# Layer 2 feed-forward hosting a tridiagonal reduction: two steps in one block, the router worked out a step ahead

## The chip, the cores and the metric

One program on one core of a Trainium2 chip. The metric is device time in microseconds (us). TensorE is the matrix engine (PE in the rows, PEld for its weight loads), VectorE is DVE, ScalarE is ACT, GpSimd is POOL.

## The reference, cut to what matters

The whole model has four layers, each with a graph part and a feed-forward part, over x of 32 x 256 rows of 128. The change concerns the feed-forward part of layer 2, a mixture of eight experts of which two are weighted for each row:

```python
def _L2_ffn_ref(x, Wg, bg, W1, b1, W2, b2):
    xf = x.reshape(-1, D)
    gate_logits = xf @ Wg + bg
    top_w, top_i = jax.lax.top_k(gate_logits, TOP_K)
    top_w = jax.nn.softmax(top_w, axis=-1)
    w_dense = jnp.sum(jax.nn.one_hot(top_i, E, dtype=xf.dtype) * top_w[..., None], axis=1)
    out = jnp.zeros_like(xf)
    for e in range(E):
        h = jax.nn.gelu(xf @ W1[e] + b1[e], approximate=False)
        out = out + w_dense[:, e:e + 1] * (h @ W2[e] + b2[e])
...
x = x + _L2_ffn_ref(_layernorm(x, axis=-1), L2_ffn_Wg, L2_ffn_bg, L2_ffn_W1, L2_ffn_b1, L2_ffn_W2, L2_ffn_b2)
```

Layer 3 needs the eigenvectors of a 256 x 256 Laplacian made of adj alone:

```python
L_norm = d_inv_sqrt[:, None] * L * d_inv_sqrt[None, :]
_, U = jnp.linalg.eigh(L_norm)
```

## The kernel before, in words

**Two works in one loop.** `moe` goes over the 8,192 rows in 16 steps of four tiles of 128 rows. In the same loop it hosts the first part of the eigenvalue problem: `Reduction` brings the Laplacian to tridiagonal form by 256 Householder reflections, 16 of them in each step. A reflection depends on the one before it. The first eight steps work on both tiles of the matrix (`tiles` is [0, 1]), the last eight on the lower tile alone ([1]).

**One reflection**, number n of a step. TensorE forms the sum of squares of the column (`tensor_dots`, L2993); VectorE reads it (`vector_v`, L3040 first) and, with one power on GpSimd (L3029), makes the vector v (`hh_v`, L3056), its last row being L3068. TensorE spreads v to a row (L3003), multiplies the matrix by it (L3008, L3014); ScalarE copies the row (L3022, L3024). VectorE goes on in `vector_w` (L3082 first), makes the next column `hh_xe` (L3108), which the next `tensor_dots` waits for, and updates the matrix (L3111, L3099, and L3123 at the start of the next `vector_v`).

**The experts** lie around that. For expert e of a step TensorE does `up` (L2074: x times W1, in four pieces), ScalarE the Gelu (L2148), TensorE `down` (L2079: times W2), VectorE `add` (L2230: weights by the gate and adds to `l2f_acc`). An expert goes with two reflections: `up` of the next expert stands around `tensor_rows` of the odd one, `down` around that of the even one. `add` stands between `vector_v` and `vector_w` of the odd reflections from n = 3 on. Each engine does its instructions in the order in which they are written.

**The router** of a step stands at the step's start: TensorE multiplies by Wg (L2066); VectorE takes the largest two (L2182 to L2191), makes two selection masks (L2194, L2197), takes ScalarE's tanh of the gap (L2156) to the gates (L2204 to L2215); TensorE turns the gates (L2092), ScalarE copies them (L2160), TensorE makes the gated sum of b2 (L2099), VectorE starts `l2f_acc` with it (L2220). Then the layernorm of the next step's rows: L174 and L177 on VectorE, L193 and L195 on GpSimd, L185 on VectorE after reflection 2, the turn on TensorE (L203) and the copy on ScalarE (L210) near the step's end. The end of a step is `add(7)` and the copy of `l2f_acc` to x (L2249).

**What sets the order.** `steps` makes a hardware loop (L71) of two steps; a step is one `nc.Block()`, at whose end all engines meet. There are two such loops, of four rounds each, and so 16 blocks and three jumps back in each loop:

```python
    with nc.Fori(0, n // 2) as half:
        for k in range(2):
            core.turn(k)
            body(half * 2 + (first + k), sets[k], sets[1 - k])
```

## Time and profile before

| | us |
|---|---|
| median of 3 runs | 5820.2 (5812.35 to 5824.6) |
| profiled execution, its own time | 5827.95 |
| its span | 5826.1 |
| the 16 steps, from the first L3040 to the last L2249's end | 2444.35 to 4331.91: 1887.6 |
| busy over the whole span | PE 4259.3, DVE 3912.2, ACT 1856.0, POOL 720.5 |

A row of the trace has the start and the duration in us, the engine, the line of the kernel, the operation, the output and the inputs, their sizes and the number of merged instructions; in brackets, the idle time of the engine before it and what ended it. Consecutive L3040 rows are one reflection apart, which makes them the clock of this loop.

### The profile page before, as it was taken

Reading aid. Unit: us, or ns where it says so; the run is one execution under the profiler, and the core shown is the slowest. Engines: PE = TensorE matmul, PEld = TensorE weight load, DVE = VectorE, ACT = ScalarE, POOL = GpSimd, SP = SyncE. Lnnn points to the kernel's source line nnn. Section 1 sums busy time; section 2 is a strip of 40 time slices with the busy share of each in tenths; the row PEclk is TensorE's granted clock in tenths of the full one; section 3 lists DMA queues with packets and bytes.
Section 4 is the critical chain, followed back from the end, with each engine's and each line's share of the span. In section 5 each row is a group of like instructions: output and inputs, shape, how many; then the busy total and the mean of one; then the engine's idle time right before and its main releaser. Section 6 shows DMA issues by size and latency. Waiting matters only on the chain. (4 is left out here: it accounts for less than half of the span.)

```text
span 5826.1 us, 86145 instructions
## 1 busy us (share of the span) xinstructions
PE 4259.3 (73%) x25938; PEld 3244.5 (56%) x25938; DVE 3912.2 (67%) x18572; ACT 1856.0 (32%) x4781; POOL 720.5 (12%) x955
## 2 busy tenths in 40 slices
PE   6958888875997899888888888888860010675775
PEld 5746666653665788766666675656540010454564
DVE  6946666633786445487878788878879999344223
ACT  4634444322664455422222223323320000121232
POOL 1001111010000000011111110001010000146332
PEclk9979999988998999899989999999985555898998
DMA  1010000000000000000000000000000000001456
GB/s 35 1 33 1 1 1 1 1 2 9 1 1 25 22 1 1 1 1 1 1 1 1 1 1 1 1 1 1 1 1 0 0 1 0 1 28 45 152 166 190
DMA packets 84826, 107.57 MB, mean 18 GB/s; under 512 B 13064, under 2 KB 64912, under 8 KB 84368
## 3 DMA queue, kind: packets, MB, share of 16 engines
q1 hardware_dynamic: 75152, 82.89, 4.8%
q0 software_dynamic: 9216, 19.19, 0.9%
q8 instruction: 211, 3.46, 0.2%
q14 instruction: 247, 2.02, 0.1%
HBM read 78.68 MB, written 23.37 MB: 18 GB/s over the span
## 5 line engine op out<-in xcount | busy, mean ns | idle before, releaser
L2074 PE MATMUL PS<-xnT,l2f_w 128*128 128x512 f32 x1024 | 553.0, 666 | 0.0
L2079 PE MATMUL PS<-l2f_w,l2f_hT 128*128 128x128 f32 x4096 | 541.8, 289 | 7.0 <-DVE l2f_acc L2230 7.0
L2148 ACT ACTIVATE l2f_hT<-PS,l2f_b 128x512 f32<-128x512 f32 x512 | 351.3, 686 | 576.3 <-PE PS L2074 555.3
L2079 PEld LDWEIGHTS PS<-l2f_w,l2f_hT 128*128 128x128 f32 x4096 | 502.6, 201 | 7.5 <-issue 7.5
L3029 POOL TENSOR_TENSOR hh_scalars<-hh_scalars,hh_half 128x1 f32<-128x1 f32 x256 | 169.5, 662 | 1473.3 <-DVE hh_scalars L3040 1473.3
L1782 PE MATMUL PS<-l2g_hT,l2g_wih 128*128 128x128 f32 (+3 forms) x1152 | 304.6, 416 | 11.7 <-DVE l2g_hT L1918 11.7
L2074 PEld LDWEIGHTS PS<-xnT,l2f_w 128*128 128x128 f32 x1024 | 190.1, 207 | 138.2 <-issue 138.2
L1782 PEld LDWEIGHTS PS<-l2g_hT,l2g_wih 128*128 128x128 f32 x1152 | 220.0, 198 | 62.4 <-DVE l2g_hT L1918 19.8
L1838 ACT ACTIVATE l2g_gates<-PS,l2g_bias 128x128 f32<-128x128 f32 (+3 forms) x576 | 202.1, 424 | 157.6 <-PE PS L1788 120.3
L3003 PEld LDWEIGHTS PS<-ident,hh_v 128*128 128x128 f32 x768 | 114.0, 201 | 215.3 <-DVE hh_v L3056 202.9
L3003 PE MATMUL PS<-ident,hh_v 128*128 128x128 f32 x768 | 150.8, 308 | 98.0 <-DVE hh_v L3056 97.1
L2762 ACT ACTIVATE l3f_hT<-PS,l3f_pk 128x256 f32<-128x256 f32 x284 | 117.4, 470 | 326.3 <-PE PS L2728 324.2
L3014 PEld LDWEIGHTS PS<-hh_v,hh_a 128*128 128x128 f32 x1280 | 180.8, 199 | 68.8 <-ACT hh_v_row L3022 60.4
L3022 ACT ACTIVATE hh_v_row<-PS 128x256 f32<-128x256 f32 (+1 forms) x256 | 84.0, 328 | 398.3 <-PE PS L3003 398.2
L2993 PEld LDWEIGHTS PS<-hh_xe 128*128 128x128 f32 x768 | 112.6, 200 | 169.9 <-issue 101.7
L3024 ACT ACTIVATE hh_p_row<-PS,hh_scalars 128x256 f32<-128x256 f32 (+1 forms) x256 | 107.6, 420 | 307.0 <-DVE hh_scalars L3086 307.0
L3014 PE MATMUL PS<-hh_v,hh_a 128*128 128x1 f32 x1280 | 177.5, 249 | 35.6 <-ACT hh_v_row L3022 25.8
L3739 PE MATMUL PS<-ident,eb_z 128*128 128x128 f32 x4 | 1.1, 427 | 264.8 <-PEq L3176 264.8
L3008 PE MATMUL PS<-hh_a,hh_v 128*128 128x256 f32 (+1 forms) x768 | 192.4, 362 | 0.0
L2993 PE MATMUL PS<-hh_xe 128*128 128x2 f32 x768 | 120.1, 249 | 88.0 <-issue 42.8
L2230 DVE SCALAR_TENSOR_TENSOR l2f_acc<-PS,l2f_wd,l2f_acc 128x128 f32<-128x128 f32 x512 | 144.2, 345 | 41.7 <-PE PS L2079 23.9
L2807 POOL DMA_INDIRECT routed_y<-l3f_y,l3f_slot x142 | 135.9, 957 | 253.2 <-DVE l3f_slot L2784 227.7
(689 smaller groups left out, 10790.0 us busy)
## 6 DMA issues: line engine op xcount, KB each, us to landing
l3f_pk<-L_ffn_pack_dram SPq DMA_DIRECT2D x71, 580.0 KB, 3.9
l3f_xs<-routed_rows SPq DMA_DIRECT2D x71, 132.0 KB, 2.2
l3f_yb<-routed_y SPq DMA_DIRECT2D x32, 256.0 KB, 4.4
l2f_w<-L_ffn_W_dram SPq DMA_DIRECT2D x16, 256.0 KB
out_dram<-x_resident SPq DMA_DIRECT2D x16, 256.0 KB, 4.4
l0f_inw<-L_ffn_hy_in_w_T_dram SPq DMA_DIRECT2D x1, 2336.0 KB, 8.4
routed_y<-l3f_y,l3f_slot POOLq DMA_INDIRECT x142, 3.5
routed_rows<-l3f_rows,l3f_at POOLq DMA_INDIRECT x128, 2.3
```

What stands on the lines that cost most here:

```text
L1782: ins = nc.tensor.matmul(out(g), wih[:, p - 1, g, :], windows(src, p, t), start=(t == 0 or g % 2 == 0), stop=(t == 0))
L1838: nc.scalar.activation(gates[:, c, g, 0:size], PS[:, 3 * c + bank, at:at + size], ACT.Tanh if g == 2 else ACT.Sigmoid, bias=bias[:, 0, p - ...
L2074: nc.tensor.matmul(PS[:, 2 + k, :], w1[:, e, k * PT:(k + 1) * PT], core.xnT[:, :], start=True, stop=True).then_inc(s["h_psum"], 1)
L2079: last = nc.tensor.matmul(PS[:, e_bank(e), t * PT:(t + 1) * PT], hT[:, e % 2, k, t * PT:(t + 1) * PT], w2[:, e, k, :], start=(k == 0), sto ...
L2148: nc.scalar.activation(hT[:, e % 2, k, :], PS[:, 2 + k, :], ACT.Gelu, bias=b1[:, e, k:k + 1]).then_inc(s["gelu_done"], 1)
L2230: nc.vector.scalar_tensor_tensor(out=acc[:, t, :], in0=PS[:, e_bank(e), t * PT:(t + 1) * PT], scalar=wd[:, t, e:e + 1], in1=acc[:, t, :], ...
L2807: nc.gpsimd.indirect_dma_start(out=core.scratch.y[:, :], out_offset=bass.IndirectOffsetOnAxis(ap=slot[:, g, a:a + 1], axis=0), in_=y[:, g ...
L2993: last = nc.tensor.matmul(PS[:, self.small, N:N + 2], self.xe[:, t, 0:1].to_broadcast([PT, PT]), self.xe[:, t, :], start=(t == tiles[0]), ...
L3003: last = nc.tensor.matmul(PS[:, self.small, t * PT:(t + 1) * PT], self.vb[:, t:t + 1].to_broadcast([PT, PT]), self.core.ident[:, :], start ...
L3008: last = nc.tensor.matmul(PS[:, self.wide, c0:N], self.vb[:, t:t + 1].to_broadcast([PT, PT]), self.A[:, t, c0:N], start=(t == tiles[0]), s ...
L3014: last = nc.tensor.matmul(PS[:, self.small, N + 2 + t:N + 3 + t], self.A[:, j, t * PT:(t + 1) * PT], self.vb[:, j:j + 1], start=(j == tile ...
L3029: self.core.nc.gpsimd.tensor_tensor(self.sc[:, 2:3], self.sc[:, 0:1], self.half[:, :], ALU.pow)\
```

## The change: what it does

- `body` now does two steps (32 reflections, experts 0 to 15 as `e % ALL`), in one block; `steps` is called for 8 pairs instead of 16 steps, so there are 8 blocks, and a round of a loop has four steps. There are two rounds and one jump back in each loop.
- The router and the layernorm of the next step are cut into six pieces on VectorE, which stand between `vector_v` and `vector_w` of reflections 0 (`norm_stats`), 2 (`norm_rows`), 6 (`largest`), 8 (`chosen`), 10 (`gates`) and 14 (`first_sum`) of each half of a pair; all work for the step after. TensorE's parts stand with experts 1 (`turn_rows`), 2 (`gate_logits`), 5 (`gates_by_expert`) and 6 (`sum_of_b2`), behind the second half of `up`, ScalarE's with experts 1, 3 and 5.
- `l2f_acc` and `l2f_wd` have two halves, one for each step of a pair.
- The first step's router is done once ahead of the loops, in a block of its own (`first_gates`).
- `norm_root`, the layernorm's root on GpSimd, stands behind the root of reflection 0 or 16. The branches for a `moe` without a hosted reduction are gone.

The diff, cut to its core:

```diff
+        def norm_stats(dve, s, q, rows):
+            for t in range(G4):
+                nc.vector.bn_stats(core.bst[:, t, :], rows[:, t, :]).then_inc(s["stats_done"], 1)
...
+        def norm_rows(dve, s, q, to, rows):
+            dve.wait_ge(s["stats_ready"], G4 * (q + 1))
+            dve.wait_ge(s["rstd_ready"], q + 1)
+            for t in range(G4):
+                nc.vector.tensor_scalar(core.xn_all[:, to, t, :], rows[:, t, :], core.mv[:, t, 0:1],
...
+        def gate_logits(pe, s, q, to):
+            pe.wait_ge(s["xnT_ready"], q + 1)
+            for t in range(G4):
+                last = nc.tensor.matmul(PS[:, 0, t * E:(t + 1) * E], core.xnT_all[:, to, t * PT:(t + 1) * PT],
+                                        wg[:, :], start=True, stop=True)
+            last.then_inc(s["lg_psum"], 1)
...
+        def sum_of_b2(pe, s, q):
+            pe.wait_ge(s["wT_ready"], q + 1)
+            for t in range(G4):
+                last = nc.tensor.matmul(PS[:, 0, t * PT:(t + 1) * PT], wT[:, t * PT:(t + 1) * PT],
+                                        b2[:, :], start=True, stop=True)
+            last.then_inc(s["b2_psum"], 1)
...
+        def first_gates(s):
+            with nc.Block() as block:
...
+                @block.vector
+                def _(dve):
+                    largest(dve, s, 0)
+                    chosen(dve, s, 0)
+                    gates(dve, s, 0, 0)
+                    first_sum(dve, s, 0, 0, X[:, 0:G4, :])
...
                 @block.gpsimd
                 def _(pool):
...
+                    for n in range(M * R):
+                        red.pool_root(pool, s, n)
+                        if n % R == 0:
+                            norm_root(pool, s, n // R)
...
-                    for e in range(ALL):
...
+                    for e in range(ENDS):
+                        q, to = e // ALL, (e // ALL + 1) % 2
+                        red.tensor_dots(pe, s, 2 * e + 1, tiles)
+                        if e + 1 < ENDS:
                             up(e + 1, range(0, 2))
...
+                        red.tensor_rows(pe, s, 2 * e + 1, tiles)
+                        if e + 1 < ENDS:
                             up(e + 1, range(2, FK))
-                        if e == ALL - 2:
-                            pe.wait_ge(s["acc_ready"], 1)
-                            ln_tensor(core, pe, s)
+                        if e % ALL == 1:
+                            turn_rows(pe, s, q, to)
+                        if e % ALL == 2:
+                            gate_logits(pe, s, q, to)
+                        if e % ALL == 5:
+                            gates_by_expert(pe, s, q, to)
+                        if e % ALL == 6:
+                            sum_of_b2(pe, s, q)
                         pe.wait_ge(s["gelu_done"], FK * (e + 1))
...
+                        if e % ALL == ALL - 1:
+                            dve.wait_ge(s["acc_step"], G4 * (e + 1))
+                            nc.vector.tensor_copy(rows_of(m), acc[:, m, :, :]).then_inc(s["x_done"], 1)
+
+                    for n in range(M * R):
+                        q, to, part = n // R, (n // R + 1) % 2, n % R
+                        reflect(n, red.vector_v)
+                        if n % 2 and n >= 3:
+                            add((n - 3) // 2)
+                        if part == 0:
+                            norm_stats(dve, s, q, rows_of(q + 1))
+                        if part == 2:
+                            norm_rows(dve, s, q, to, rows_of(q + 1))
+                        if part == 6:
+                            largest(dve, s, q)
+                        if part == 8:
+                            chosen(dve, s, q)
+                        if part == 10:
+                            gates(dve, s, q, to)
+                        if part == 14:
+                            first_sum(dve, s, q, to, rows_of(q + 1))
+                        reflect(n, red.vector_w)
+                    add(ENDS - 1)
...
-            steps(core, sets, STEPS // 2, lambda i, s, other: body(i, s, other, [0, 1]))
-            steps(core, sets, STEPS // 2, lambda i, s, other: body(i, s, other, [1]), STEPS // 2)
...
+        first_gates(sets[1])
+        PAIRS = STEPS // M
+        steps(core, sets, PAIRS // 2, lambda p, s, other: body(p, s, other, [0, 1]))
+        steps(core, sets, PAIRS // 2, lambda p, s, other: body(p, s, other, [1]), PAIRS // 2)
...
-        if n == self.HH - 1:
+        if n == 2 * self.HH - 1:
             behind(self.w_row_made)
             self.update_by_w(dve, s, tiles, mark)
```

The order on TensorE at the start of a step of the kernel before, from the dots of reflection 0 to those of reflection 1 (`l2f_w_144` is W1, `l2f_b_147` is b2):

```order
L2993 MATMUL PS<-hh_xe 128x2 x2
L2066 MATMUL PS<-l2f_wg,xnT 128x8 x4
L2074 MATMUL PS<-xnT,l2f_w_144 128x512 x2
L3003 MATMUL PS<-ident,hh_v 128x128 x2
L3008 MATMUL PS<-hh_a,hh_v 128x256 x2
L3014 MATMUL PS<-hh_v,hh_a 128x1 x4
L2074 MATMUL PS<-xnT,l2f_w_144 128x512 x2
L2092 MATMUL PS<-ident,l2f_wd 8x128 x4
L2099 MATMUL PS<-l2f_b_147,l2f_wT 128x128 x4
L2993 MATMUL PS<-hh_xe 128x2 x2
```

After the change the same stretch has reflection 0's own work and the two halves of `up` alone (the lines of `Reduction` are 53 higher):

```order
L3046 MATMUL PS<-hh_xe 128x2 x2
L2190 MATMUL PS<-xnT,l2f_w_144 128x512 x2
L3056 MATMUL PS<-ident,hh_v 128x128 x2
L3061 MATMUL PS<-hh_a,hh_v 128x256 x2
L3067 MATMUL PS<-hh_v,hh_a 128x1 x4
L2190 MATMUL PS<-xnT,l2f_w_144 128x512 x2
L3046 MATMUL PS<-hh_xe 128x2 x2
```

The product with Wg now stands in reflection 5, between the second half of `up` and the dots of reflection 6:

```order
L3056 MATMUL PS<-ident,hh_v 128x128 x2
L3061 MATMUL PS<-hh_a,hh_v 128x256 x2
L3067 MATMUL PS<-hh_v,hh_a 128x1 x4
L2190 MATMUL PS<-xnT,l2f_w_144 128x512 x2
L2080 MATMUL PS<-l2f_wg,xnT 128x8 x4
L3046 MATMUL PS<-hh_xe 128x2 x2
```

It has moved by five reflections, from ahead of the first `up` to ahead of a dots product.

On VectorE at the start of a step before, between the two parts of reflection 0:

```order
L3068 TENSOR_SCALAR hh_scalars<-hh_scalars 128x1
L2182 TENSOR_TENSOR l2f_lg<-PS,l2f_bg 128x32
L2187 MAX l2f_top<-l2f_lg 128x8 x4
L2190 MAX_INDEX l2f_idx<-l2f_top,l2f_lg 128x8 x4
L2191 TENSOR_TENSOR l2f_gap<-l2f_top 128x4
L2194 CAST l2f_idxf<-l2f_idx 128x8
L2197 TENSOR_TENSOR l2f_eq<-l2f_iota,l2f_idxf 128x32 x2
L3082 SCALAR_TENSOR_TENSOR hh_junk,hh_scalars<-hh_v_row,PS 128x256
```

After the change, between the two parts of reflection 6:

```order
L3121 TENSOR_SCALAR hh_scalars<-hh_scalars 128x1
L2086 TENSOR_TENSOR l2f_lg<-PS,l2f_bg 128x32
L2091 MAX l2f_top<-l2f_lg 128x8 x4
L2093 TENSOR_TENSOR l2f_gap<-l2f_top 128x4
L3135 SCALAR_TENSOR_TENSOR hh_junk,hh_scalars<-hh_v_row,PS 128x256
```

The index search and the masks have gone two reflections further, to reflection 8.

## Rows read from the trace of the kernel before

**Rows 1.** Windows: us, busy (instructions) of each engine, granted clock, DMA, GB/s
```profile
2444.35:3500.14 1055.79, 921.54 (x5312) 717.08 (x5312) 854.95 (x4896) 298.42 (x540) 110.54 (x144) 0.92 0.00 1
3500.14:4331.91 831.77, 698.85 (x3774) 497.12 (x3773) 686.91 (x4640) 256.28 (x536) 79.07 (x144) 0.93 0.00 1
...
2469.19:2561.03 91.84, 84.28 (x534) 66.80 (x532) 82.39 (x471) 27.62 (x50) 10.77 (x13) 1.00 0.00 1
...
2707.60:2724.00 16.40, 14.02 (x50) 9.40 (x51) 9.16 (x64) 4.29 (x8) 0.54 (x1) 0.71 0.01 1
3722.60:3798.90 76.30, 68.18 (x395) 48.42 (x393) 70.19 (x479) 26.94 (x56) 8.80 (x16) 0.99 0.00 1
```

**Rows 2.** Timeline, both tiles, reflections 13 and 14 of step 0
```profile
2549.80 1.13 DVE L2230 SCALAR_TENSOR_TENSOR l2f_acc<-PS,l2f_wd,l2f_acc 128x128 f32<-128x128 f32 x4
...
2550.84 0.41 DVE L3082 SCALAR_TENSOR_TENSOR hh_junk<-hh_v_row,PS 128x256 f32<-128x256 f32 x1
...
2552.98 0.60 PE L203 MATMUL PS<-ident,xn 128*128 128x128 f32 x4
...
2556.68 0.15 DVE L3068 TENSOR_SCALAR hh_scalars<-hh_scalars 128x1 f32<-128x1 f32 x1
...
2557.75 0.42 DVE L3082 SCALAR_TENSOR_TENSOR hh_junk<-hh_v_row,PS 128x256 f32<-128x256 f32 x1 [0.92 <-PE PS L3008]
```

**Rows 3.** Timeline, the last reflection of step 0 and the first two of step 1
```profile
2561.03 0.15 DVE L3040 TENSOR_SCALAR hh_scalars<-PS 128x1 f32<-128x1 f32 x1
...
2573.64 0.43 DVE L2249 COPY x_resident<-l2f_acc 128x512 f32 x1
...
2574.82 1.04 PE L2066 MATMUL PS<-l2f_wg,xnT 128*128 128x8 f32 x8
2575.00 0.16 DVE L3040 TENSOR_SCALAR hh_scalars<-PS 128x1 f32<-128x1 f32 x1 [0.93 <-PE PS L2993]
...
2577.40 0.19 DVE L2182 TENSOR_TENSOR l2f_lg<-PS,l2f_bg 128x32 f32<-128x32 f32 x1
...
2579.11 0.42 DVE L3082 SCALAR_TENSOR_TENSOR hh_junk<-hh_v_row,PS 128x256 f32<-128x256 f32 x1
...
2582.04 0.48 DVE L3099 SCALAR_TENSOR_TENSOR hh_nw_row<-hh_v_row,hh_scalars,hh_p_row 128x256 f32<-128x256 f32 x1
...
2583.07 0.19 DVE L2215 TENSOR_TENSOR l2f_wd<-l2f_eq 128x32 f32<-128x32 f32 x1
...
2586.89 0.69 DVE L2220 TENSOR_TENSOR l2f_acc<-x_resident,PS 128x512 f32<-128x512 f32 x1 [3.63 <-PE PS L2099]
...
2588.55 0.12 DVE L3040 TENSOR_SCALAR hh_scalars<-PS 128x1 f32<-128x1 f32 x1
```

**Rows 4.** Timeline, into steps 2 and 10 (jumps back), into step 8 (next loop)
```profile
2703.73 0.59 PE L2993 MATMUL PS<-hh_xe 128*128 128x2 f32 x2 [5.70 <-issue]
...
2707.61 0.16 DVE L3040 TENSOR_SCALAR hh_scalars<-PS 128x1 f32<-128x1 f32 x1 [7.91 <-PE PS L2993]
...
3500.14 0.16 DVE L3040 TENSOR_SCALAR hh_scalars<-PS 128x1 f32<-128x1 f32 x1 [1.08 <-PE PS L2993]
...
3708.18 0.16 DVE L3040 TENSOR_SCALAR hh_scalars<-PS 128x1 f32<-128x1 f32 x1 [4.72 <-PE PS L2993]
```

**Rows 5.** Timeline, lower tile alone: reflections 4 to 6 of step 8
```profile
3531.98 0.16 DVE L3040 TENSOR_SCALAR hh_scalars<-PS 128x1 f32<-128x1 f32 x1
...
3534.17 0.15 DVE L3068 TENSOR_SCALAR hh_scalars<-hh_scalars 128x1 f32<-128x1 f32 x1
...
3534.47 0.29 DVE L3082 SCALAR_TENSOR_TENSOR hh_junk<-hh_v_row,PS 128x128 f32<-128x128 f32 x1
...
3536.85 0.16 DVE L3040 TENSOR_SCALAR hh_scalars<-PS 128x1 f32<-128x1 f32 x1
...
3542.28 0.35 PE L2993 MATMUL PS<-hh_xe 128*128 128x2 f32 x2 [0.48 <-DVE hh_xe L3108]
...
3542.67 0.16 DVE L3040 TENSOR_SCALAR hh_scalars<-PS 128x1 f32<-128x1 f32 x1
```

More of the change, by code:

```diff
@@ new lines, in half_gap, with chosen @@
+        def half_gap(act, s, q):
+            act.wait_ge(s["gap_done"], q + 1)
+            nc.scalar.activation(gap[:, 1, :], gap[:, 0, :], ACT.Tanh, scale=0.5).then_inc(s["tanh_done"], 1)
+        def chosen(dve, s, q):
+            for t in range(G4):
+                nc.vector.max_index(idx[:, t, :], top[:, t, :], lg[:, t, :]).then_inc(s["idx_done"], 1)
+            dve.wait_ge(s["idx_done"], G4 * (q + 1))
+            nc.vector.tensor_copy(idxf[:, :, :], idx[:, :, 0:2]).then_inc(s["idxf_done"], 1)
+            dve.wait_ge(s["idxf_done"], q + 1)
+            for k in range(2):
+                nc.vector.tensor_tensor(eq[:, k, :, :], iota[:, :].unsqueeze(1).to_broadcast([PT, G4, E]),
+                                        idxf[:, :, k:k + 1].to_broadcast([PT, G4, E]), ALU.is_equal)\
+                    .then_inc(s["eq_done"], 1)
@@ new lines, in gates @@
+        def gates(dve, s, q, to):
+            dve.wait_ge(s["tanh_done"], q + 1)
+            nc.vector.tensor_scalar(wt[:, 0, :], gap[:, 1, :], 0.5, 0.5, ALU.mult, ALU.add).then_inc(s["w0_done"], 1)
+            nc.vector.tensor_scalar(wt[:, 1, :], gap[:, 1, :], -0.5, 0.5, ALU.mult, ALU.add).then_inc(s["w1_done"], 1)
+            dve.wait_ge(s["w0_done"], q + 1)
+            dve.wait_ge(s["w1_done"], q + 1)
+            dve.wait_ge(s["eq_done"], 2 * (q + 1))
+            for k in range(2):
+                nc.vector.tensor_tensor(eq[:, k, :, :], eq[:, k, :, :],
+                                        wt[:, k, :].unsqueeze(2).to_broadcast([PT, G4, E]), ALU.mult)\
+                    .then_inc(s["eqw_done"], 1)
+            dve.wait_ge(s["eqw_done"], 2 * (q + 1))
+            nc.vector.tensor_tensor(wd[:, to, :, 0:E], eq[:, 0, :, :], eq[:, 1, :, :], ALU.add)\
+                .then_inc(s["wd_ready"], 1)
@@ new lines, in first_sum, with _ @@
+        def first_sum(dve, s, q, to, rows):
+            dve.wait_ge(s["b2_psum"], q + 1)
+            nc.vector.tensor_tensor(acc[:, to, :, :], rows, PS[:, 0, :].rearrange("p (t d) -> p t d", t=G4),
+                                    ALU.add).then_inc(s["acc_ready"], 1)
+        def first_gates(s):
+            with nc.Block() as block:
+                @block.tensor
+                def _(pe):
+                    gate_logits(pe, s, 0, 0)
+                    gates_by_expert(pe, s, 0, 0)
+                    sum_of_b2(pe, s, 0)
+                @block.scalar
+                def _(act):
+                    half_gap(act, s, 0)
+                    turned_gates(act, s, 0)
+                @block.vector
[4 more added lines that the diff above has]
+                    first_sum(dve, s, 0, 0, X[:, 0:G4, :])
@@ L2046, in body @@
+        def body(pair, s, other, tiles):
+            rows_of = lambda m: X[:, bass.ts(pair * M + m, G4), :]
             with nc.Block() as block:
@@ L2137, in _ @@
                         down(e, 3).then_inc(s["e_psum"], 1)
-                        if e == 0 and not red:
-                            sum_of_b2()
                 @block.scalar
@@ L2218, in _ @@
[L2218 to L2223 removed]
+                        part(dve, s, n, pair * (M * R) + n, tiles, mark)
                     def add(e):
+                        m = e // ALL
@@ L2265, in layer_2 @@
         stage_l2_gnn(core, w)
[L2266 removed]
+        moe(core, "l2f", experts, core.reduction)
 PACK = 1160
```

228 lines of the change are left out of this document (82 added, 146 removed).

## The prediction

> **What bounds the kernel now.** I read the windows of the 16 steps first, then the timeline of a reflection in the middle of a step, then that of a step's end and start, and last the same for the lower tile.
>
> The 16 steps take 1055.79 us with both tiles and 831.77 with the lower one [rows 1]. In the middle of a step nothing but the chain of reflections counts: 13 reflections take 91.84 us, 7.06 each, at the full granted clock, with DVE busy for 82.39 and PE for 84.28 [rows 1]. So 128 reflections at that pace would be 904 us, and 152 of the first half's 1055.79 us, 19 a step, lie at the starts and ends of steps. That is where the change works.
>
> The timeline shows what they are [rows 3]. The last reflection of step 0 starts at 2561.03 and the first of step 1 at 2575.00: 13.97 us, 6.9 more than one in the middle. TensorE does all of the last expert's `down` there with nothing beside it, then `add`, the copy, and the meeting of all engines (0.93 us idle). Then reflection 0 of step 1 takes 13.55 us (2575.00 to 2588.55), 6.5 too many: the router's small instructions stand in the middle of it (L2182 at 2577.40 to L3082 at 2579.11), and from the update of the row at 2582.04 it waits for gates, turn, copy and the product with b2 (L2220 ends at 2587.58). In step 2 the same reflection takes 16.4 us at a mean granted clock of 0.71, between the 2.4 and the 1.2 GHz level [rows 1], since it follows a jump back of the loop: L3040 waits 7.91 us there, TensorE sitting 5.70 of them with no releaser but its own issue, against 1.08 us into step 8, which is reached without a jump [rows 4]. In the lower half the jump costs 4.72 [rows 4].
>
> **What the change removes, adds and moves.** I sum each half anew.
>
> *Both tiles, 8 steps in 4 pairs.* (a) 128 reflections x 7.06 = 904 us. (b) Four ends of a pair, unchanged in kind: 4 x 6.9 = 28. The ends in the middle of a pair have neither a meeting nor a lone `down`: the next expert's `up` goes on, so they cost what any reflection does, plus the copy (0.43, [rows 3]) in the gap of reflection 17, which `add` fills already: 0.5 x 4 = 2. (c) One jump instead of three: 7.91 - 0.93 = 7.0. (d) The start of a pair. Reflection 0 has no update of the matrix in front and no Wg product (1.04 us, [rows 3]). VectorE would reach L3082 some 2.4 us after L3040 (2577.40 is where it is free now), has `norm_stats` there for about 1 us (L2220's end at 2587.58 to L3040 at 2588.55, [rows 3]), and from L3082 to the next L3040 it takes 3.3 us (2557.75 to 2561.03, [rows 2, 3]); together 6.7 to 7, nothing over the mean. At the low clock after a jump, or after the block of its own, the two `up`s and the rows are late. Now step 2 is 2.9 us longer there than step 1 (16.4 against 13.5, [rows 1, 3]), 0.8 of it in the Wg product that leaves; I take 2.4 x 2 = 5. (e) The six pieces on VectorE. In the even reflections, where no `add` stands, VectorE is free at 2556.83 and waits until 2557.75 [rows 2]. `add`, 1.13 us in the same gap of an odd reflection, moves L3082 to 1.04 us after it began (2549.80, 2550.84) and the reflection still takes 7.05, so a piece of up to 1.1 us is free. `largest` and `chosen` together are now 1.7 us (2577.40 to 2579.11); apart, none of the six is over 1.2. I take 0. (f) TensorE's pieces. Four transposes (0.60 us, [rows 2]) ahead of the dots cost nothing now: they lie in the time that VectorE needs for the matrix update. The Wg product (1.04 us, [rows 3]) and the b2 product, as many matmuls, are longer than that cover by 0.4 to 0.6: 2 x 0.55 x 8 = 9. If the cover were gone, 17; if it reaches further than the row shows, 0. Sum: 904 + 28 + 2 + 7 + 5 + 9 = 955, saved 101.
>
> *Lower tile, 8 steps.* The reflection is shorter, 4.87 us without `add` (3531.98 to 3536.85) and 5.82 with it (to 3542.67) [rows 5]. So `add`'s 1.13 us cost 0.95 here: VectorE is free at 3534.32 and goes on at 3534.47, a gap of 0.15 us. The six pieces are paid nearly whole: `norm_stats` 1.0, `norm_rows` 0.9 (four tiles as in `add`; paid already now), `largest` 0.7, `chosen` 1.0, `gates` 0.65 (five small instructions, seventeen taking 1.7), `first_sum` 0.6: 4.9 a step. Fourteen reflections of a step take 76.30 with `norm_rows` among them [rows 1], so 5.39 each without. TensorE waits 0.48 us for the column ahead of the dots [rows 5], which again leaves some 0.55 of each product. Sum: 128 x 5.39 = 690; pieces 8 x 4.9 = 39; products 9; ends 4 x 6.9 less the last meeting's 0.9 = 27 (the end with both tiles bounds it from above); jump 4.72 - 1.08 = 4; copy 2; one low start 2. That is 773, saved 59. Bounds: the pieces at half price -20, at 1.2 times +8.
>
> *The block for the first router*, wholly exposed once: Wg product 1 to 1.9 us, small instructions 1.7 and 0.75, turn to L2220's end 4.3 (2583.26 to 2587.58), a meeting 0.9: 9.5 us; 8 to 14 with a low clock. GpSimd's root of the norm goes behind a root of the reduction and is needed two reflections later: 0. ScalarE is busy for 27.62 of the 91.84 us [rows 1], so its two copies and the tanh of a step find room: 0.
>
> Total: 101 + 59 - 9.5 = 150.5 us. The profiled execution's own time is 5827.95, which gives 5677; it lies 7.75 above the median of the runs, so the median should come to 5670.
>
> **Rivals.** (1) *The clock falls inside the steps: slower.* Each piece on VectorE makes TensorE pause. If it fell to 1.2 GHz for it, TensorE's 84.28 us in 13 reflections would be 168.6, 13.0 a reflection, 5.9 more. The 150 us are gone once 25 of the 256 reflections run so, three in each pair. If one piece of each step did it to two reflections, 32 x 5.9 = 189: 5860 us. For it: the low start of step 2 [rows 1]. Against it: the 13 reflections hold `norm_rows` and the pauses of every even reflection, at 1.00; the lower ones 0.99 [rows 1]. The clock follows idle stretches of many us at a step's edge. The Trainium skill (TensorE: Matmul & The Clock Gate, Part 1) says "the default state is throttled, and activity releases the throttle"; by that rule alone more pauses could bring this case about, and the two windows are what speaks against it. 5%.
> (2) *The pieces don't fit the gaps with both tiles*, because each ends in a chain of dependent small instructions: at the lower half's price, 8 x 4.9 = 39 more, 5709. For it: `chosen` is about as long as the gap. Against: `add`. 10%.
> (3) *The stall at a jump goes with the amount of code, not with the jumps*: then all of it comes back in the longer body, 2 x 7.0 + 2 x 3.6 = 21 us, 5691. Against: step 8's code is as new as any, and L3040 waits 1.08. The Trainium skill (Runtime: NRT & Kernel Launch, Instruction fetch mechanics) says that a taken branch out of the window breaks a sequential prefetch; the 7.91 against 1.08 agrees, and the rival has little room. 8%.
> (4) *More is hidden*: lower pieces at half price, the products at nothing, 5632. For it: the four transposes, of 0.60 us, were hidden whole [rows 2]. Against: the gap of 0.15 us [rows 5]. 12%.
> (5) *The middle of a pair isn't free*: something that the block's end settled (the next rows' turn, `l2f_acc`, the bank of `down`) is waited for at reflection 16, and the seven or so us of an end stay: 8 x 6.9 = 55, and what follows from a lower clock; 5725 to 5770. 3%.
>
> **How the numbers follow.** The forecast, 5650 to 5690, has 62%. The unknown costs (pieces, products, first block, starts at the wrong clock 12) give about 40 either way, which takes in cases 3 and 4 and most of 2: 5630 to 5710. Only case 1 isn't faster. A difference under 0.2% (12 us) can't be told from none here; faster 0.94, within 0.01, slower 0.05.
>
> **What would show it.** L3040 to L3040 at 7.05 us across the middle of a pair, as elsewhere; reflection 0 of a pair at 7 (9 to 10 at a low clock) instead of 13.5 and 16.4; the even lower reflections with a piece 0.6 to 1.1 longer than 4.87; two waits of 7.9 and 4.7 us for jumps; reflections 5 and 13 of a half 0.5 longer. A granted clock below 0.95 inside a pair would mean case 1, a 7.6 to 8.2 us reflection with a piece case 2, and a wait at reflections 16 and 17 case 5.

## The result, and the profile after

The changed kernel takes 5664.27 us (median of 4 runs, 5662.9 to 5666.4) against 5821.17 for the kernel before on the same chip (4 runs, 5812.35 to 5824.6): a ratio of 0.9733, 95% interval 0.9716 to 0.975. That is 157 us less; the forecast was 5670, and the case it names, 5650 to 5690, is the one that came. The profiled execution's own time went from 5827.95 to 5662.93, 165 us.

The first lines of the profile's page, after the change. VectorE is busy for 3910.9 us, against 3912.2 before: its work is as long as it was, and the gain is idle time.

```profile
span 5661.2 us, 85818 instructions
PE 4180.7 (74%) x25958; PEld 3200.6 (57%) x25958; DVE 3910.9 (69%) x18595; ACT 1849.0 (33%) x4781; POOL 717.6 (13%) x955
```

The clock of the reflections is L3093 now; it was L3040. The windows of after that answer to [rows 1]: the steps with both tiles, those with the lower one, reflection 0 of the second pair, and 7 us across that pair's reflections 16 and 17, where one step ends and the next begins (columns as in [rows 1]).

```profile
2461.65:3411.90 950.25, 866.40 (x5311) 679.80 (x5312) 853.18 (x4897) 294.71 (x538) 107.99 (x144) 0.98 0.00 1
3411.90:4171.65 759.75, 659.73 (x3774) 475.61 (x3774) 684.02 (x4640) 252.01 (x536) 79.38 (x144) 0.98 0.00 1
2698.51:2706.63 8.12, 8.12 (x30) 4.72 (x31) 6.34 (x41) 3.50 (x6) 1.82 (x3) 0.81 0.00 1
2818.50:2825.50 7.00, 6.34 (x41) 4.88 (x40) 6.54 (x36) 2.23 (x4) 1.88 (x2) 1.00 0.00 1
```

1055.79 became 950.25 and 831.77 became 759.75: 177.6 us saved in the loops, where the forecast had 160 (955 and 773). The mean granted clock rose from 0.92 and 0.93 to 0.98 in both, which is the pauses at the steps' edges gone, not a faster chip: in the middle of a step it was 1.00 before.

What the loops gave and the whole did not is at their front. The block for the first router ends later than reflection 0 began before. Three rows of after, then the row of before that shows where the same stage began there:

```profile
2445.81 0.87 DVE L174 BATCH_NORM_STATS2 bn_stats<-x_resident 128x6 f32<-128x128 f32 x4 [0.76 <-PEq L2034]
...
2459.49 0.69 DVE L2145 TENSOR_TENSOR l2f_acc<-x_resident,PS 128x512 f32<-128x512 f32 x1 [3.86 <-PE PS L2139]
...
2461.65 0.16 DVE L3093 TENSOR_SCALAR hh_scalars<-PS 128x1 f32<-128x1 f32 x1 [1.47 <-PE PS L3046]
```

```profile
2437.91 0.87 DVE L174 BATCH_NORM_STATS2 bn_stats<-x_resident 128x6 f32<-128x128 f32 x4 [0.76 <-PEq L2034]
```

From L174 to the first clock row it is 15.84 us (2445.81 to 2461.65); before, 6.44 (2437.91 to 2444.35, [rows 1]). So the block costs 9.4 us; the forecast had 9.5. The other 7.9 us (2437.91 to 2445.81) lie ahead of anything that the change touches; the last section weighs them. With 4.6 us less behind the loops the account closes: 177.6 - 9.4 - 7.9 + 4.6 = 164.9.

**The middle of a pair.** Timeline of VectorE in the second pair of after: step 3's reflections 0 and 1, which are the pair's 16 and 17. `norm_stats` for the next step stands in the first, `add` and the copy of the finished step in the second.

```profile
2813.91 0.15 DVE L3093 TENSOR_SCALAR hh_scalars<-PS 128x1 f32<-128x1 f32 x1
...
2816.93 0.87 DVE L2045 BATCH_NORM_STATS2 bn_stats<-x_resident 128x6 f32 x4 [0.18 <-DVE hh_scalars L3121]
...
2821.11 0.15 DVE L3093 TENSOR_SCALAR hh_scalars<-PS 128x1 f32<-128x1 f32 x1
...
2823.99 1.13 DVE L2278 SCALAR_TENSOR_TENSOR l2f_acc<-PS,l2f_wd,l2f_acc 128x128 f32<-128x128 f32 x4
...
2825.28 0.43 DVE L2284 COPY x_resident<-l2f_acc 128x512 f32 x1 [0.16 <-DVE l2f_acc L2278]
...
2828.75 0.15 DVE L3093 TENSOR_SCALAR hh_scalars<-PS 128x1 f32<-128x1 f32 x1
```

7.20 and 7.64 us where [rows 3] had 13.97 and 13.55: there is no wait for a meeting, and the clock is 1.00 in the window above. The copy is paid (0.59 over 7.05: its 0.43 us and the 0.16 in front of it), `norm_stats` nearly not (0.15).

**The end of a pair and the jump.** After the last reflection of pair 0 (2686.27) the next starts at 2698.51, 12.24 us on. The other two ends with both tiles that have no jump behind them take 13.99 (pair 2) and 12.49 (pair 3). Into pair 2 there is a jump back, and the interval is 16.11:

```profile
2686.27 0.15 DVE L3093 TENSOR_SCALAR hh_scalars<-PS 128x1 f32<-128x1 f32 x1
...
2688.30 1.22 PE L3056 MATMUL PS<-ident,hh_v 128*128 128x128 f32 x4 [2.45 <-DVE hh_v L3109]
2689.32 1.91 PE L3061 MATMUL PS<-hh_a,hh_v 128*128 128x256 f32 x4
...
2691.97 3.82 PE L2196 MATMUL PS<-l2f_w,l2f_hT 128*128 128x128 f32 x32
...
2698.51 0.16 DVE L3093 TENSOR_SCALAR hh_scalars<-PS 128x1 f32<-128x1 f32 x1 [1.04 <-PE PS L3046]
...
2936.95 0.93 PEld L3046 LDWEIGHTS PS<-hh_xe 128*128 128x128 f32 x4 [5.78 <-issue]
...
2938.00 0.16 DVE L3093 TENSOR_SCALAR hh_scalars<-PS 128x1 f32<-128x1 f32 x1 [4.96 <-PE PS L3046]
```

The wait at the jump is 4.96 us, against 7.91 at the jump of [rows 4] and 1.04 where none is. In the lower half's jump it is 4.54, against 4.72. What has gone from the 7.91 is a second pause. TensorE waits for nothing but its own issue for about as long as before (5.59 us ahead of the matmul, 5.78 ahead of its weight load; 5.70 in [rows 4]), but in the kernel before the four matmuls of the dots stood apart, and it paused again between the second and the third:

```profile
2706.99 0.59 PE L2993 MATMUL PS<-hh_xe 128*128 128x2 f32 x2 [2.67 <-issue]
```

The other two jumps of before with both tiles have that second pause too (2.94 and 2.51 us), and wait 8.29 and 7.69; its lower jumps, with two matmuls in the dots, don't have it, nor has any jump of after. Why, is open: no run varied it.

**The two products of TensorE.** Reflections 5 and 13 of every step are longer: 7.50 and 7.89 us. The b2 product ends as the dots of the next row begin, and the clock row waits for them:

```profile
2798.05 1.15 PE L2139 MATMUL PS<-l2f_b,l2f_wT 8*128 8x128 f32 x8
2799.13 0.61 PE L3046 MATMUL PS<-hh_xe 128*128 128x2 f32 x4
2799.78 0.16 DVE L3093 TENSOR_SCALAR hh_scalars<-PS 128x1 f32<-128x1 f32 x1 [0.75 <-PE PS L3046]
```

The Wg product does the same for less (0.95 us at 2740.94, and a wait of 0.36 at 2742.37).

**The lower tile.** VectorE in the second pair of the lower half: reflection 2, with `norm_rows`, and the plain reflection 4:

```profile
3611.63 0.16 DVE L3093 TENSOR_SCALAR hh_scalars<-PS 128x1 f32<-128x1 f32 x1
...
3614.02 1.12 DVE L2062 TENSOR_SCALAR xn<-x_resident,mean_var,rstd 128x128 f32 x4
3615.05 0.28 DVE L3135 SCALAR_TENSOR_TENSOR hh_junk<-hh_v_row,PS 128x128 f32<-128x128 f32 x1
...
3617.39 0.16 DVE L3093 TENSOR_SCALAR hh_scalars<-PS 128x1 f32<-128x1 f32 x1
...
3623.21 0.16 DVE L3093 TENSOR_SCALAR hh_scalars<-PS 128x1 f32<-128x1 f32 x1
...
3628.08 0.16 DVE L3093 TENSOR_SCALAR hh_scalars<-PS 128x1 f32<-128x1 f32 x1
```

5.76 us with the piece, 4.87 without: 0.89 of its 1.12 are paid, about what the gap of 0.15 us in [rows 5] said (0.97).

### The profile page after: what moved, and what is told of

Its sections match the earlier page's. It is cut to its first block and busy times, and to the rows that moved or that the text cites. A ratio compares the mean times of both kernels' runs of the same rounds, so it can differ in the third digit from the quotient of the medians.

```text
span 5661.2 us, 85818 instructions
## 1 busy us (share of the span) xinstructions
PE 4180.7 (74%) x25958; PEld 3200.6 (57%) x25958; DVE 3910.9 (69%) x18595; ACT 1849.0 (33%) x4781; POOL 717.6 (13%) x955
## 5 line engine op out<-in xcount | busy, mean ns | idle before, releaser
L2196 PE MATMUL PS<-l2f_w,l2f_hT 128*128 128x128 f32 x4096 | 527.9, 283 | 3.5 <-DVE l2f_acc L2278 3.5
L2190 PE MATMUL PS<-xnT,l2f_w 128*128 128x512 f32 x1024 | 510.9, 622 | 0.0
L2196 PEld LDWEIGHTS PS<-l2f_w,l2f_hT 128*128 128x128 f32 x4096 | 487.0, 195 | 3.7 <-issue 3.7
L2190 PEld LDWEIGHTS PS<-xnT,l2f_w 128*128 128x128 f32 x1024 | 177.5, 194 | 125.1 <-issue 124.2
L3056 PEld LDWEIGHTS PS<-ident,hh_v 128*128 128x128 f32 x768 | 108.2, 193 | 181.0 <-DVE hh_v L3109 176.3
L3056 PE MATMUL PS<-ident,hh_v 128*128 128x128 f32 x768 | 144.8, 298 | 76.6 <-DVE hh_v L3109 76.2
L3046 PEld LDWEIGHTS PS<-hh_xe 128*128 128x128 f32 x768 | 106.3, 191 | 127.9 <-ACT l2f_hT L2240 44.8
L3046 PE MATMUL PS<-hh_xe 128*128 128x2 f32 x768 | 116.9, 245 | 64.5 <-DVE hh_xe L3161 41.0
L3176 DVE SCALAR_TENSOR_TENSOR hh_a<-hh_nw_row,hh_v,hh_a 128x256 f32<-128x256 f32 (+1 forms) x384 | 158.6, 440 | 0.3
```

What stands on the lines that cost most here:

```text
L2190: nc.tensor.matmul(PS[:, 2 + k, :], w1[:, e % ALL, k * PT:(k + 1) * PT], core.xnT_all[:, e // ALL, :], start=True, stop=True)\
L2196: last = nc.tensor.matmul(PS[:, 6, t * PT:(t + 1) * PT], hT[:, e % 2, k, t * PT:(t + 1) * PT], w2[:, e % ALL, k, :], start=(k == 0), stop= ...
L3046: last = nc.tensor.matmul(PS[:, self.small, N:N + 2], self.xe[:, t, 0:1].to_broadcast([PT, PT]), self.xe[:, t, :], start=(t == tiles[0]), ...
L3056: last = nc.tensor.matmul(PS[:, self.small, t * PT:(t + 1) * PT], self.vb[:, t:t + 1].to_broadcast([PT, PT]), self.core.ident[:, :], start ...
L3176: c = mark(self.core.nc.vector.scalar_tensor_tensor(out=self.A[:, t, c0:N], in0=self.nwrow[:, c0:N], scalar=self.vb[:, t:t + 1], in1=self. ...
```

## The experiments

All are variants of the changed kernel. They ran in three groups, each group on one chip with runs of the kernel before among them; the medians of before in the groups are 5837.23, 5825.86 and 5836.83, where the result's was 5821.17. Across groups a ratio can be off by some 16 us: in the first group, which has no run of the changed kernel, the time of the variant without jumps lies 25 us under the changed kernel's 5664.27 and its loops are 26.5 shorter, but by the ratios it would be 41. So the differences below are taken from the loops of the traces. "The loops" are the two windows, from the first clock row to the last one of both tiles, and on to the end of the last copy; before has 1055.79 + 831.77 = 1887.6 of them, after 1710.0.

### One step a block, the router still ahead

```
-    M, R = 2, red.HH
+    M, R = 1, red.HH
...
+            at = 0 if s is sets[0] else 1
...
-                            nc.vector.tensor_copy(rows_of(m), acc[:, m, :, :]).then_inc(s["x_done"], 1)
+                            nc.vector.tensor_copy(rows_of(m), acc[:, (at + m) % 2, :, :]).then_inc(s["x_done"], 1)
```

The other places of the two-fold buffers take the same `at`.

> The router in six pieces a step ahead, as in the change, but one step in a block: 16 blocks of 16 reflections, three jumps back in each loop, as in the kernel before. It undoes the pairing alone. My theory, that both parts count, and that the pairing buys eight ends of a block and four jumps: eight ends at 5.3 to 6.9 us more than a reflection in the middle (some 49 us), four jumps at 4 to 5 us (20), eight starts at 1 to 2 us (10), so 5664 + 79 = 5743 us, and reflection 0 of a step at 7 to 9 us instead of 13.5 to 16.4. Rival, that the router alone was the cost of a step's edge: within 20 us of the changed kernel, 5664 to 5684. Second rival, that the pairing was nearly all: 5800 or more.

5738.84 us (5736.84 to 5741.47), 0.9829 (0.9814 to 0.9844). Its two windows:

```profile
2457.62:3448.24 990.62, 884.45 (x5311) 694.71 (x5312) 857.25 (x4897) 297.61 (x540) 106.20 (x144) 0.96 0.00 1
3448.24:4244.30 796.06, 678.28 (x3774) 490.70 (x3773) 684.69 (x4640) 253.42 (x536) 79.34 (x144) 0.95 0.01 1
```

The loops take 1786.7. So the router worked out ahead saves 100.9 in them (1887.6 - 1786.7), less 9.4 for the first block; two steps in one block save a further 76.7 (1786.7 - 1710.0), eight ends of a step and four jumps, where 79 had been expected. (By the ratios it would be 56.) The two together are the 177.6: both halves of the change work.

With eight ends of a step this run also shows best what one consists of. Windows from the last reflection of a step to the first of the next: without a jump at the full clock, without one at a low clock, and with a jump at each.

```profile
2567.05:2577.87 10.82, 6.65 (x53) 6.39 (x54) 9.27 (x46) 0.86 (x2) 0.85 (x1) 1.00 0.00 1
2686.83:2702.09 15.26, 7.09 (x53) 6.79 (x54) 9.27 (x46) 2.14 (x3) 0.84 (x1) 0.85 0.01 4
2812.18:2827.78 15.60, 11.42 (x53) 10.90 (x54) 9.46 (x46) 0.86 (x2) 0.84 (x1) 0.65 0.00 1
2936.51:2954.87 18.36, 10.35 (x53) 9.99 (x54) 9.38 (x46) 2.14 (x3) 0.84 (x1) 0.68 0.01 3
```

The same instructions take 10.82 or 15.60 us by the granted clock alone (1.00 and 0.65; TensorE busy 6.65 and 11.42). With a jump the two are 4.4 and 2.8 us longer. Of [rows 3]'s 6.9 over the mean, then, some 3.8 are left at the full clock (10.82 less 7.06), and the rest goes with the clock.

### The six pieces in one place

Everything that the router needs for the next step stands in reflection 12, TensorE's products ahead of `down`.

```
-                        if part == 0:
+                        if part == 12:
                             norm_stats(dve, s, q, rows_of(q + 1))
-                        if part == 2:
                             norm_rows(dve, s, q, to, rows_of(q + 1))
...
+                        if e % ALL == 5:
+                            turn_rows(pe, s, q, to)
+                            gate_logits(pe, s, q, to)
+                            gates_by_expert(pe, s, q, to)
+                            sum_of_b2(pe, s, q)
```

> Two steps in a block as in the change, but the six pieces on VectorE stand together in reflection 12 of each half, one behind the other, with TensorE's and ScalarE's parts between them (GpSimd's root too). It undoes the spreading alone; the same work is done. Theory: a serial chain of some 11.7 us takes the place of pieces that cost 1.3 (both tiles) and 5.7 us (lower tile) a step: 8 x 10.4 + 8 x 6 = 131 us more, and 2 to 3 us a step for TensorE's clock, which should fall to 1.2 GHz behind the pause: 5664 + 131 + 40 = 5835 us. Rival, that the spreading is of no account once the steps are paired (the rest of the work goes on beside the chain): under 40 us more, 5704 at most.

5914.74 us (5910.17 to 5921.84), 1.0132 (1.0116 to 1.0147): slower than before the change by 1.3%, and 80 us more than I had expected. The loops take 1960.0 us, 250 more than after. The timeline of that reflection in step 0, its clock rows (L3083 here) and TensorE between them, and two windows, one of the quiet stretch ahead and one of the reflection:

```profile
2545.40 0.15 DVE L3083 TENSOR_SCALAR hh_scalars<-PS 128x1 f32<-128x1 f32 x1
...
2551.54 1.24 PE L2070 MATMUL PS<-ident,xn 128*128 128x128 f32 x4 [6.52 <-DVE xn L2062]
...
2553.47 1.87 PE L2080 MATMUL PS<-l2f_wg,xnT 128*128 128x8 f32 x8 [0.69 <-ACT xnT L2075]
...
2559.77 2.07 PE L2139 MATMUL PS<-l2f_b,l2f_wT 8*128 8x128 f32 x8 [0.68 <-ACT l2f_wT L2134]
...
2561.77 3.78 PE L2196 MATMUL PS<-l2f_w,l2f_hT 128*128 128x128 f32 x16
2565.35 0.86 PE L3046 MATMUL PS<-ident,hh_v 128*128 128x128 f32 x4
...
2570.65 0.15 DVE L3083 TENSOR_SCALAR hh_scalars<-PS 128x1 f32<-128x1 f32 x1
```

```profile
2500.00:2540.00 40.00, 36.96 (x228) 28.42 (x227) 35.58 (x206) 12.50 (x23) 5.05 (x6) 1.00 0.00 1
2545.40:2570.65 25.25, 15.01 (x78) 13.12 (x79) 11.27 (x70) 2.24 (x5) 2.12 (x3) 0.66 0.00 1
```

25.25 us instead of 7.06. TensorE idles 6.52 us for the normed rows, and what follows runs at half pace: the Wg product takes 1.87 us where after has 0.95, the b2 product 2.07 against 1.15, `down`'s sixteen matmuls 3.78; only at 2567.72 do sixteen take 2.03 again. The granted clock of the reflection is 0.66, between its levels of 1.2 and 2.4 GHz. But the clock isn't the most of the 18 us: against the changed kernel's times it adds some 4 to these rows, by my estimate (0.9, 0.9 and 1.8, and 0.6 for the transposes). TensorE goes by the written order: `hh_v` was there at 2547.4, and its turn (L3046 here) starts at 2565.35, behind the whole chain and behind half of `down`, which in the changed kernel is done while VectorE works. Spread, the same pieces and products cost 12 us in the eight steps with both tiles, 1.5 a step (2.1 and 10.1, in the table below), and in one place 18 a step. The half pace is what rival 1 of the prediction would have looked like. The Trainium skill (TensorE: Matmul & The Clock Gate, Part 1) has the throttled clock as the default, which activity releases; by that, the long pause brings it back, and this trace agrees. The pauses of the spread pieces don't do so: the window of after at 2818.50 is at 1.00.

### No jump

Each loop of two rounds as two loops of one.

```
-        steps(core, sets, PAIRS // 2, lambda p, s, other: body(p, s, other, [0, 1]))
-        steps(core, sets, PAIRS // 2, lambda p, s, other: body(p, s, other, [1]), PAIRS // 2)
+        for first in range(0, PAIRS, 2):
+            tiles = [0, 1] if first < PAIRS // 2 else [1]
+            steps(core, sets, 2, lambda p, s, other: body(p, s, other, tiles), first)
```

> The changed kernel with each loop of two rounds written as two loops of one round: the same blocks and the same instructions are executed, but neither jump back is taken, and the program is longer. Theory, that the wait goes with the jump: the two waits of 3.9 and 5.2 us more than at a boundary without a jump vanish, and the low clock behind them: 5664 - 9 to 12 = 5653 us. Rival, that it goes with the amount of code that is new to the engines: no gain, 5664, or some us more.

5639.26 us (5633.85 to 5643.93), 0.9663 (0.965 to 0.9676). The loops take 1683.5 us, 26.5 less than after; 9 to 12 were expected. The jump is indeed gone: the clock rows at the boundaries wait 0.72 to 1.06 us, and the one into the second loop 1.68. But the jumps explain only two fifths of the gain. The windows:

```profile
2453.12:3394.15 941.03, 862.70 (x5311) 678.14 (x5312) 852.32 (x4896) 293.86 (x537) 107.42 (x144) 0.99 0.00 1
3394.15:4136.63 742.48, 657.84 (x3774) 475.92 (x3773) 676.39 (x4640) 256.57 (x536) 79.36 (x144) 0.98 0.00 1
```

The experiment changed two things, not one. 83,953 instructions run instead of 85,818, with the same matmuls in the windows. The difference is register arithmetic of VectorE, which computes addresses: within the loops the trace of after has 1,873 such instructions and this one 3, since in a loop of one round every address is a constant. The reflections differ with it: a lower one with `add` takes 5.73 us instead of 5.82, one with `norm_rows` 5.67 instead of 5.76, and of the scattered ones of 7.2 to 7.4 (both tiles) and 6.15 (lower) that after has at fixed places one is left, of 7.24. Reflections 1 to 30 of the pairs, which no jump touches, are together 17.1 us shorter (4.4 with both tiles, 12.7 with the lower); the four reflections at the two jumps give 10.6, and the other first and last ones take back 1.2. Nothing of mine had the 17.1 in the sum. That the register instructions themselves cost it is likely and not shown apart from the shorter stream of instructions as such.

The windows of two ends of a pair in the same run, neither with a jump:

```profile
2676.25:2690.20 13.95, 9.92 (x53) 9.52 (x54) 9.40 (x46) 0.86 (x2) 0.84 (x1) 0.76 0.00 0
3146.70:3157.50 10.80, 6.75 (x53) 6.49 (x54) 9.32 (x46) 0.86 (x2) 0.84 (x1) 0.98 0.00 0
```

Equal work, and 3.15 us apart by the clock alone (0.76 and 0.98): the lone `down` of 32 matmuls takes 5.91 us in the first and 3.82 in the second. It needn't be `down` that the low clock meets: in the end of pair 0 of after, 12.24 us long, `down` takes 3.82 too, and it is the turn and the product ahead of it (1.22 and 1.91 us in the rows above) that are long, where the 10.82 us of the run with one step a block have 0.71 and 1.03. Ends of a pair vary so within one run, and a difference of a few us between variants can't be read from the ends.

### Four steps a block

`M, R = 4, red.HH`, the buffers at `m % 2`; each half is one round, so there is no jump here either.

> Four steps in a block instead of two: four blocks of 64 reflections, no jump back taken, everything else as in the change. Theory: four more ends in the middle (22 us), four starts (5) and two jumps (9) go: 5664 - 36 = 5628 us. Rival, that ends in the middle of a block aren't free (clock, semaphores, code): under 10 us gained.

5620.37 us (5618.41 to 5625.89), 0.963 (0.9615 to 0.9645). The loops take 1663.4 us, 20.2 less than without jumps: four ends and starts fewer, 5.0 each. That agrees with 4 us and more for a meeting with the `down` in front of it. The middle of a block costs the copy alone wherever it was looked at, here with three steps' ends in one block (7.41 us with both tiles).

### Both kernels once more

> The changed kernel once more, as the measure for the runs of this call and, by its ratio to the kernel before, for those of the call before. Theory: its 16 steps take 1710 us from the first L3093 to the last copy, as in the first trace (950.3 and 759.8 for the halves), and the ratio to the kernel before is 0.973. Rival, that the waits at the jumps vary from chip to chip: the same reflections, but boundaries that differ by some us, and a ratio off by up to 0.003.

> The kernel before once more, for a trace on the same chip: 16 steps at 1887.6 us (1055.8 and 831.8), with six jumps back at 4 to 8 us over a plain boundary. If the chip accounts for the 16 us that the kernel before was slower in the last call, it should be in these boundaries or outside the steps; the reflections should be at 7.05, 5.82 and 4.87.

The changed kernel, again: 5670.49 us (5666.07 to 5674.97), 0.9725 (0.9706 to 0.9744); its loops take 1709.9 us, and the intervals repeat within 0.1 us save at the jumps (16.27 for 16.11, 16.81 for 16.47). The kernel before, one run: 5838.7, loops 1891.1 (1055.69 + 835.41) and 3945.9 us outside them, where the first trace had 1887.6 and 3938.5. So the loops repeat within 4 us, and the code outside them, the same in all runs of a kernel, within 7.4 (3945.9 less 3938.5; 6.7 between the two traces of after).

### The two products ahead of the next row's turn

The products with Wg and b2 go where TensorE waits for v, ahead of `tensor_rows`.

```
+                        if e % ALL == 2:
+                            gate_logits(pe, s, q, to)
+                        if e % ALL == 6:
+                            sum_of_b2(pe, s, q)
                         red.tensor_rows(pe, s, 2 * e + 1, tiles)
                         if e + 1 < ENDS:
                             up(e + 1, range(2, FK))
...
-                        if e % ALL == 2:
-                            gate_logits(pe, s, q, to)
...
-                        if e % ALL == 6:
-                            sum_of_b2(pe, s, q)
```

> The changed kernel with TensorE's product with Wg and that with b2 moved ahead of the rows of reflections 5 and 13 (behind the first half of up, where TensorE waits for v) instead of behind the second half of up, ahead of the dots. Theory: TensorE's pause there covers them, reflections 5 and 13 of each half go from 7.50 and 7.89 back to 7.05 with both tiles (10 us in eight steps) and from 5.98 and 6.37 to about 5.9 with the lower one (3 us): 12 to 13 us less than the changed kernel. Rival, that the rows are then late instead of the dots: no gain, within 3 us.

5658.53 us (5653.77 to 5660.47), 0.9702 (0.9684 to 0.9721), 12.0 less than the changed kernel in the same group. Reflection 5 fell from 7.50 to 7.05 us, as expected; reflection 13 only from 7.89 to 7.43, and the lower ones from 5.98 to 5.82 and from 6.37 to 6.09. TensorE there:

```profile
2787.53 1.15 PE L2139 MATMUL PS<-l2f_b,l2f_wT 8*128 8x128 f32 x8
2788.61 0.71 PE L3056 MATMUL PS<-ident,hh_v 128*128 128x128 f32 x4
```

The 1.15 us of the b2 product don't fit ahead of the turn of the reflector (L3056) whole. `hh_v` was written by 2788.18, and the turn starts 0.43 us later; in the reflection before it, without a product, it starts 0.05 later. Reflections 5 and 13 with both tiles give 8 x (0.45 + 0.46) = 7.3 us and the lower ones 8 x (0.16 + 0.28) = 3.5; the rest is the net of the ends and starts of pairs, which vary with the clock both ways (10.75 and 10.70 for two ends that took 12.24 and 13.98 without the edit, but 17.93 for one that took 16.27). So the intervals show 10.8 of the 12.

### Eight steps a block, products early

`M, R = 8, red.HH`, one round of two blocks, the first with both tiles and the second with the lower, and the edit above.

> Two blocks of eight steps, no jump back, addresses without registers, and the two products early as in the run before this one: the version that should beat both. Theory: against four steps in a block (ratio 0.963) two more ends and starts go (2 x 6.5 us) and 12 us by the products: ratio 0.959, some 82 us less than the changed kernel by its ratio of 0.973. Rival, that the longer block brings nothing further: ratio 0.961 by the products alone, or 0.963.

> Two blocks of eight steps with the products early, once more, as the measure for the run after it: 5594 us and 1638 us for its 16 steps.

5594.37 us (5592.47 to 5604.65), 0.9599 (0.9579 to 0.9619), and in another group 5594.75 (5588.01 to 5604.76), 0.9585 (0.9569 to 0.9601). The loops take 1638.4 and 1636.4 us, 25 and 27 less than with four steps a block and the products late. 0.959 had been expected, and 25 us (13 for two ends and starts, 12 for the products): the parts add.

### The copy of a finished step on ScalarE

On top of the last one:

```
+                        if e % ALL == 0 and q:
+                            act.wait_ge(s["acc_step"], G4 * e)
+                            nc.scalar.activation(rows_of(q - 1), acc[:, (q - 1) % 2, :, :], ACT.Copy)\
+                                .then_inc(s["x_done"], 1)
```

The last step of a block keeps its copy on VectorE, and `first_sum` waits for the copy before it writes to the same half of `l2f_acc` again.

> As the run before, with the copy of a finished step to x on ScalarE instead of VectorE (all but the last step of a block). Theory: the 0.37 us by which reflection 17 of a step's follower is longer than its neighbours with both tiles (7.42 against 7.05), and the 0.46 with the lower one (6.19 against 5.73), are this copy of 0.43 us: they vanish in 14 steps, 6 us, 5588 us. Rival, that the wait for the last add, not the copy, makes them long: no gain.

5587.52 us (5584.2 to 5592.13), 0.9573 (0.956 to 0.9587), 7.2 less than the same without it in its group, where 6 had been expected. The times of the two overlap (5588.01 to 5604.76 without it), so it is the intervals that show the gain. The copy's row and the clock row behind it (L3101 here), then the windows:

```profile
2814.23 0.62 ACT L2257 ACTIVATE x_resident<-l2f_acc 128x512 f32<-128x512 f32 x1
2814.43 0.15 DVE L3101 TENSOR_SCALAR hh_scalars<-PS 128x1 f32<-128x1 f32 x1
```

```profile
2459.11:3371.30 912.19, 850.25 (x5311) 670.47 (x5312) 847.62 (x4890) 298.07 (x544) 113.18 (x144) 1.00 0.00 1
3371.30:4088.89 717.59, 649.64 (x3774) 467.10 (x3773) 673.81 (x4633) 263.74 (x543) 79.49 (x144) 1.00 0.00 1
```

The reflection that held the copy takes 7.04 us instead of 7.42, the lower one 5.73 instead of 6.19: 5.9 us in the fourteen steps, of the 6.6 by which the loops are shorter. This is the fastest version: 80 us less in the loops than the changed kernel, or 1.6 points of the ratio. With both tiles 912.19 us hold 128 reflections, 7.13 each, where 7.06 was the pace in the middle of a step before [rows 1]. What is left over that pace is the one end (12.12), the one start (8.85) and the b2 product (0.38 in each step).

## Why the prediction was right, and where its terms were off

**What bounds it** was read rightly: with both tiles the pace of 7.06 us held in all places without one of the named additions (7.05 in the rows around them), and everything gained came from the edges of the steps.

**The upper half**, 955 forecast and 950.25 measured, by the intervals of L3093:

| term | forecast | measured |
|---|---|---|
| 128 reflections at 7.06 | 904 | 904 |
| four ends, one jump | 28 + 7 | 22.7 + 3.9 |
| starts of pairs, over 7.06 | 5 | 4.9 (8.76, 8.12, 9.51, 6.71) |
| copies in reflection 17 | 2 | 2.3 |
| six pieces on VectorE | 0 | 2.1 |
| scattered reflections of 7.1 to 7.3 | 0 | 0.6 |
| the two products | 9 | 10.1 |

The ends and the jump are the terms that were mis-sized most. The jump was priced by the wait of 7.91 at one jump of before, which was fair for that kernel (8.29 and 7.69 at its other two) but read only one of its two pauses of TensorE: 5.70 us, and 2.67 more in the middle of the dots. The second is gone in the changed kernel, and its jump waits 4.96, 3.9 over an end without a jump. The ends were all priced by the one of [rows 3]; with the jump put at 3.9, the four of after lie 5.1 to 6.9 over the mean, and what moves them is where the low clock falls in the last reflection, as the runs with one step a block and without jumps show. The prediction had the clock follow "idle stretches of many us"; in the end of pair 0 the low level stands right behind TensorE's pause of 2.45 us for `hh_v`, while the 10.82 us of the run with one step a block have a pause as long and no low clock. What decides it is open. The pieces cost up to 0.18 us a reflection instead of nothing, the most in `chosen`'s reflection 8 and `norm_stats`'s 16. Of the products, the b2 product is longer than the Wg product (1.15 against 0.95), which the forecast took to be alike, and costs 0.83 instead of 0.55; the Wg product costs 0.44. Their sum is near the 9 because one was put too low and the other too high.

**The lower half**, 773 forecast and 759.75 measured. I take 4.87 for an even and 5.82 for an odd reflection as the base (684.2; 681.8, since the first odd one of a pair, 5.22, has no `add`). That base is 8 us below the 690 which 5.39 each had given, and 2 of them come back in scattered reflections of 6.15; 5.39 had been a mean over a stretch that held one of 6.15, one of 5.92 and one of 5.03. The pieces cost 38.3 (39), by their means `norm_rows` 0.89, `largest` 0.63, `chosen` 1.00, `gates` 0.64, `first_sum` 0.54 and `norm_stats` 1.05 in reflection 0 and 1.12 in reflection 16. The products cost 5.7 (9): TensorE's cover reached further than the 0.48 us of [rows 5] suggested, 0.16 for the Wg product and 0.55 for the other. The ends cost 22.6 (27), at 11.3 us each and 12.0 for the last, the jump 5.1 (4), the starts 1.7 (2), the copies 2.4 (2). Those sum to 759.6.

**The first block** cost 9.4 (9.5).

**The rivals.** (1) The clock doesn't fall inside a pair: 1.00 in the window of reflections 16 and 17, and as well from 2707 to 2914, 2947 to 3157, 3450 to 3590 and 3620 to 3775 us, each nearly a whole pair. It does fall behind a pause of 6.52 us, as the run with one lump shows. (2) The pieces fit the gaps with both tiles: they cost 2.1 us in all, not 39. (3) The stall at the jump didn't grow with the longer body; it is shorter. And where the jumps were taken away, bodies of about the same length ran with waits of 0.72 to 1.68 at the boundaries. It is the jump that costs. (4) Less was hidden than this rival had and a little more than the forecast had: 5632 was 32 us too low; of the 13.3 us by which the lower half stayed under the forecast, 3.3 for the products and 0.7 for the pieces were of its kind. (5) Reflection 16 takes 7.20 and 17 7.64; nothing waits there.

The forecast was 5677 for the profiled execution, and that came to 5662.93: 14 us too high. The loops were 17.6 us shorter than the sum, and the code outside them 3.3 us longer (7.9 ahead, 4.6 back), though its time had been taken as fixed. So the mechanism came true and its terms were off both ways; that the median fell within 6 us of 5670 is in part luck: it lies 1.3 us above the profiled execution, where it had been put 7.75 below.

## What to carry to other kernels

Where a chain of small steps sets the pace, look first at what stands between rounds: an engine meeting with a lone tail in front of it cost 4 to 8 us here, a jump back 3 to 5 more (up to 8.7 in the kernel before), and both go when the next round's first work is put into the current one's gaps. Cut such work into pieces no longer than the gap, and write them where they leave nothing of the chain behind them in an engine's order: the same pieces and products cost 1.5 us a step with both tiles when spread and 18 in a lump. A loop of few rounds may be worth writing out, for the register instructions among the small ones as much as for the jump.
